# Reordered loads, hyper products and early weight work in the first two stages of a four-layer conditioned block

## The chip, the cores and the metric

One Trainium2 chip, all 8 cores, each running the same program on its own 4 of 32 sequences; nothing passes between the cores. The metric is the device time in microseconds of the slowest core.

## The reference

Input `x` is 32 sequences of 256 tokens by 256 features, `cond` is one vector of 64 per sequence. Four layers follow each other, all in float32:

```python
# layer 0: norm, with a bias row made from the condition
out = (x - mean) * rsqrt(var + 1e-5) * weight + bias
x = (out + tanh(cond @ lin_w.T + lin_b)[:, None]) * weight + bias
# layer 1: attention (16 heads of 16) and a gated feed-forward of 1024
ada(x, g, b) = (cond @ g.T) * rmsnorm(x) + cond @ b.T
x = x + (cond @ attn_alpha.T) * attention(ada(x, ...), W_q, W_k, W_v, W_o)
x = x + (cond @ ffn_alpha.T) * ((silu(h @ gate_w.T) * (h @ hidden_w.T)) @ out_w.T + out_b)   # h = ada(x, ...)
# layer 2: an adapter whose two matrices are made from the condition ("hyper")
Wd_b = Wd + 0.1 * (cond @ Wdd.T + bdd)      # 128 x 256 for each sequence
Wu_b = Wu + 0.1 * (cond @ Wdu.T + bdu)      # 256 x 128 for each sequence
x = x + relu(x @ Wd_b.T + bd) @ Wu_b.T + bu
# layer 3: gated, with 8-bit activations and ternary down weights
u = (x * (cond @ norm_w.T + 1) * rsqrt(mean(x*x) + 1e-6)) @ up_w.T
h = val * gelu(gate)                        # val, gate = split(u)
x = x + quant8(h) @ ternary(down_w).T
```

`Wdd` and `Wdu` together are 16 MB, and every core reads them whole.

## The kernel before

Each engine's program is written out by hand, with semaphores; nothing is scheduled by a planner. Every engine runs `iteration(i, ...)` for i = -1 to 5, and the sequences go through a pipeline: in iteration i the front (norm, q, k and v) works on sequence a = i+1, the head pairs on i, the layer-1 feed-forward, the adapter and layer 3's products on b = i-1, and the last product and the output on c = i-2. "Stage 0" here is iteration 0 (pairs of sequence 0, front of sequence 1) and "stage 1" is iteration 1, which also holds the first feed-forward. An iteration begins with slots 3 to 11 (`EARLY` to `SLOTS`-1), one head pair in each, and ends with a part without slots (`to_features(M1, xs)`, the transposes of the attention output, `qk_project`, `out_project`, `v_project`, the first pairs of the next sequence). Engines take their instructions strictly in order, so the place of a step in an engine's program is its priority.

Float32 products are made from three passes over a high part (float32r) and a low part: for every weight ScalarE writes `_hi`, and VectorE or GpSimd writes `_lo` = loaded - hi (`projection_low`, `out_low`, `hidden_weight_low`, `up_low`, `low`).

**Hyper products.** The 16 MB come as 16 loads of 1 MB (`hyper_load(n)`) into three buffers `hload`; load n waits until product n-3 is done. `hyper_fill(n)` on TensorE multiplies load n (8 matmuls), `hyper_copy(n)` on VectorE moves the result to `hout`, and SyncE stores two of them at a time (4 DMAs, `hyper_store`). The fills stand at fixed places: 0 to 4 in iteration -1, 5 to 8 in slots 5, 7, 9 and 11 of iteration 0, 9 to 12 at its end, 13 to 15 in slots 5, 6 and 7 of iteration 1 (`FILL_AT`). Two of the buffers and `hout` lie where the layer-3 weights `wup` go, so `wup` is loaded only when all 16 are stored (`hyper_all_stored`).

**Queues.** All large loads are issued by SyncE, one after the other, among waits. In iteration -1 it issues x, the small weights, `wqkv`, load 0, `wdn` (the down weights), loads 1 and 2; then it waits for the gate rows, stores them, and issues `wo` and load 3. In iteration 0 come loads 4 and 5, `wgh` (2 MB, gate and hidden) in two chunks among loads 6 and up to 12; in iteration 1 loads 13 to 15 with `wout` behind them, then `wup`.

**Ternary work.** `down_mean` (VectorE), `down_sum` (TensorE), `down_quantise`, `down_cut` and `down_trits` (VectorE) turn `wdn` into `wdq`; all stand in iteration -1.

Of the kernel before, what the change touches and what calls it, by code (L numbers as in the profile page):

```python
# [62 lines left out]
def main_block(nc, ctx, d, t):  # L63
# [101 lines left out]
    half = sb("half", [P, T])  # L165
    warm = sb("warm", [P, 1])
# [7 lines left out]
    def bank(name, n):  # L174
# [25 lines left out]
        first_full c0_first w_loaded table_warm lin_loaded first_steps  # L200
# [10 lines left out]
    FILL_AT = {(0, 5): 5, (0, 7): 6, (0, 9): 7, (0, 11): 8, (1, 5): 13, (1, 6): 14, (1, 7): 15}  # L211
    FILLS_BEFORE_FFN = 13
# [15 lines left out]
    UP_AT = {10: (0, 1), 11: (2, 3)}  # L228
# [14 lines left out]

    def fill_bank(n):

        return M1 if n in (13, 15) else M0
# [54 lines left out]
    def _(sp):  # L301
# [36 lines left out]
        def setup_loads(i):  # L338

            if i == -1:  # L340
                sp.dma_start(small[:, SEQS + D:SMALL], d["small"][:, SEQS + D:SMALL]).then_inc(s["small_loaded"], 16)
                sp.dma_start(t["w2"][:, :], d["ln_w"].partition_broadcast(P)).then_inc(s["w_loaded"], 16)
                sp.dma_start(t["ident_bd"][:, :], d["ident_bd"]).then_inc(s["ident_loaded"], 16)
                whole("wqkv")
                hyper_load(0)
                sp.dma_start(wdn.rearrange("p (k n) -> p k n", k=FT), d["wdn"].rearrange("(k p) n -> p k n", p=P)
                             ).then_inc(s["wdn_loaded"], 16)
                hyper_load(1)
                hyper_load(2)
            if i == 1:  # L350
                hyper_run(range(13, 16))
                whole("wout")
                hyper_run(range(16, 17))
                sp.dma_start(deltas[:, :, :], d["deltas"]).then_inc(s["deltas_loaded"], 16)
                hyper_run(range(17, FILLS + len(hload)))

        def setup_rest(i):

            if i == -1:
                sp.wait_ge(s["row_steps"], 5)  # L360
                sp.dma_start(d["rows"], rows[:, :, :]).then_inc(s["rows_stored"], 16)
                whole("wo")
                hyper_run(range(3, 4))
            if i == 0:
                hyper_run(range(4, 6))
                chunk("wgh", 0)
                hyper_run(range(6, 7))
                chunk("wgh", 1)
                hyper_run(range(7, 13))
# [7 lines left out]
        def iteration(i, front, pairs, ffn, tail):  # L377
# [31 lines left out]
            if tail:  # L409
# [4 lines left out]
        sp.wait_ge(s["out_stored"], 16 * SEQS)  # L414

    @block.tensor
    def _(pe):
# [90 lines left out]
        def values(i, g):  # L508
# [3 lines left out]
            if g == 0:  # L512
                after(pe, s["y_ready"], at(i, 1, 0))
            if g == 2:
# [17 lines left out]
        def column_products():  # L532
# [3 lines left out]
            for v in range(5):  # L536
                for k in range(K):
                    c = (2 * v + k) * SEQS
                    mm = pe.matmul(S[:, 0, c:c + SEQS], colw[:, v, k * P:(k + 1) * P], cond1[0:C, :], start=True,
# [14 lines left out]
        def hyper_fill(n):  # L554
# [8 lines left out]
            if n == 13:  # L563
                pe.wait_ge(s["hf_ready"], 2)
            if n == 14:
# [6 lines left out]
        def hidden_tile(b, pairs, tail, f, halves=(0, 1)):  # L572
# [4 lines left out]
            if b == 0 and f in (3, 4):  # L577

                pe.wait_ge(s["hyper_copied"], FILLS - 4 + f)
# [61 lines left out]
        def last_output(c):  # L641
# [4 lines left out]
            pe.wait_ge(s["h3_ready"], at(c, 4, 4))  # L646
# [124 lines left out]
        def iteration(i, front, pairs, ffn, tail):  # L771
            a, b, c = i + 1, i - 1, i - 2
            for slot in range(EARLY, SLOTS):
# [33 lines left out]
                if pairs and slot < PAIRS + 3:  # L807
                    key_scores(i, slot - 3)
                if tail and pairs and slot == TAIL_AT:
# [37 lines left out]
            if i == 0:  # L847
                hyper_fill(9)
# [8 lines left out]
            if front:  # L857
                if a == 0:
                    pe.wait_ge(s["wqkv_lo"], K)
                    pe.wait_ge(s["col_steps"], 2)  # L860
# [33 lines left out]
            if i == 0:  # L894
                hyper_fill(10)
# [6 lines left out]
            if front:  # L902
                v_project(0, (1,))
                v_project(1, (0, 1)).then_inc(s["v_full"], 1)
                pair_in(a, 0)
            if i == 0:
                hyper_fill(11)
# [26 lines left out]
            if a <= 1:  # L934
                hyper_fill(4 if a == 0 else 12)
# [10 lines left out]
        column_products()  # L946

        pe.wait_ge(s["ident_copied"], 2)
# [5 lines left out]
    def _(act):  # L954
        A = nc.scalar.activation

        def setup():
# [9 lines left out]
            A(rows[:, 0, :], OB[0:SEQS, 0, 0:D], ACT.Tanh).then_inc(s["tanh_ready"], 1)  # L967
            act.wait_ge(s["ident_loaded"], 16)
            nc.scalar.copy(t["ident_r"][:, :], t["ident"]).then_inc(s["ident_copied"], 1)
            nc.scalar.copy(t["ident_b"][:, :], t["ident"]).then_inc(s["ident_copied"], 1)  # L970
            act.wait_ge(s["first_full"], 1)
            nc.scalar.copy(c0[:, :], ST[:, 0, 0:D]).then_inc(s["c0_first"], 1)

        def projection_high(k):

            act.wait_ge(s["wqkv_loaded"], 16)
            nc.scalar.copy(t["wqkv"][0][:, k, :], loaded["wqkv"][:, k, :]).then_inc(s["wqkv_hi"], 1)
# [6 lines left out]
        def hidden_weight_high(n):  # L984

            if n == 0:

                act.wait_ge(s["rows_stored"], 16)
                act.wait_ge(s["col_steps"], 2)
# [88 lines left out]
        def iteration(i, front, pairs, ffn, tail):  # L1078
            a, b, c = i + 1, i - 1, i - 2
            for slot in range(EARLY, SLOTS):  # L1080
# [15 lines left out]
                if tail and not ffn and slot == TAIL_AT:  # L1096

                    act.wait_ge(s["hqt_full"], at(c, 2, 2))
# [15 lines left out]
                if a == 0 and slot == PAIRS + 1:  # L1114
# [5 lines left out]
                    projection_high(0)  # L1120
# [7 lines left out]
                if i == 1 and slot == 9:  # L1128
                    high("wout")
# [3 lines left out]
                if front and slot == PAIRS + 3:  # L1133
# [5 lines left out]
                    if a == 0:  # L1139
                        projection_high(1)  # L1140
            if i == 1:
                up_high(4)
                up_high(5)
# [39 lines left out]
            if i == -1:  # L1183
                high("wo")
            if front:
# [72 lines left out]
    def _(dve):  # L1258
        dve.memset(half[:, :], -0.5).then_inc(s["init_dve"], 1)
        dve.memset(eps[:, :], EPS_RMS).then_inc(s["init_dve"], 1)  # L1260
        dve.memset(v_ext[:, :, :, :], 1.0).then_inc(s["init_dve"], 1)

        def setup():
# [6 lines left out]
            setup_conditions()  # L1270
# [32 lines left out]

        def setup_columns():

            dve.wait_ge(s["colw_full"], 1)
            cps = S[:, 0, 0:10 * SEQS].rearrange("p (v b) -> p v b", b=SEQS)
            cview = cols[:, :, :].rearrange("p b v -> p v b")
# [613 lines left out]
```

## Time and profile before

| | us |
|---|---|
| three runs | 319.92, 320.31, 323.83 (median 320.31) |
| the profiled execution | 318.77 |
| its slowest core (4), first to last instruction | 317.0 |
| the other cores | 311.3 to 316.9 |
| TensorE busy on core 4 | 271.2 (86%) |
| mean granted TensorE clock | 0.962 |

The profiled execution's own time is 1.8 us above the span of its slowest core. All rows below are from core 4 of it unless a row names another core, and times within it count from the span's start.

### The profile page before, as it was taken

How to read it: one execution, taken by the hardware profiler on the slowest of the kernel's cores; microseconds unless marked ns; L12 is line 12 of the kernel's file. 1: busy time of each engine (PE TensorE's matmuls, PEld its weight loads, DVE VectorE, ACT ScalarE, POOL GpSimd, SP SyncE). 2: the span in 40 equal slices, each digit the busy share in tenths (PEclk: the TensorE clock that was granted, in tenths of full speed). 3: DMA queues.
4: the chain of work that ended last, by engine and by line, in shares of the span. 5: the costliest groups of instructions: out<-in, count | busy, mean ns of one | idle time of the engine just before them, and what ended most of it. 6: DMA issues, size and time to landing. Idle time of an engine off the chain costs nothing.

```text
span 317.0 us, 5404 instructions; the slowest of 8 cores (311.3 to 317.0 us)
## 1 busy us (share of the span) xinstructions
PE 271.2 (86%) x2048; PEld 208.9 (66%) x2048; DVE 192.6 (61%) x402; ACT 173.0 (55%) x357; POOL 89.7 (28%) x102
## 2 busy tenths in 40 slices
PE   1498289939888995899998999999999979999994
PEld 0444145416566685788786889877778957899872
DVE  1779546705776835454899726468974235883475
ACT  2334236765576584856586665667756334644422
POOL 4101000475202194953012551120303115044200
PEclk9999857987999997999999999999999999999999
DMA  6987899873997276021000001100000020000000
GB/s 138 333 281 210 239 333 310 273 269 86 177 319 239 62 87 248 0 88 48 1 2 0 35 2 30 41 16 0 3 33 2 2 64 2 2 1 0 2 33 33
DMA packets 10245, 32.03 MB, mean 101 GB/s; under 512 B 1250, under 2 KB 4899, under 8 KB 7660
## 3 DMA queue, kind: packets, MB, share of 16 engines
q1 hardware_dynamic: 9990, 31.62, 33.6%
q8 instruction: 16, 0.26, 0.3%
q10 hardware_dynamic: 230, 0.08, 0.1%
q14 instruction: 9, 0.07, 0.1%
HBM read 29.58 MB, written 2.11 MB: 100 GB/s over the span
## 4 chain that ended last, share of the span: by engine, by line
PE 62%; DVE 12%; DMA 11%; ACT 5%; POOL 4%; issue 3%; SPq 1%; ACTq 0%; DVEq 0%; POOLq 0%
PE M L435 16%; PE TB L424 4%; DMA hload<-in_hyper 4%; PE ST L435 4%; DMA wup_in<-in_wup 4%; PE M L568 3%; PE OB L435 3%; PE S L473 3%; PE OB L518 3%; PE S L424 3%; PE ST L504 3%; PE TB L461 3%; PE OB L424 2%; DVE mx L1369 2%; DMA cond_dup<-in_cond_dup 2%
## 5 line engine op out<-in xcount | busy, mean ns | idle before, releaser
L1782 POOL TENSOR_TENSOR hl<-hf,hh 128x256 fp32r<-128x256 f32 x32 | 24.5, 768 | 80.1 <-ACT hh L1028 79.9
L1369 DVE TENSOR_REDUCE mx<-S 128x4 f32<-128x1024 f32 x32 | 39.0, 1218 | 5.7 <-PE S L473 5.6
L1105 ACT ACTIVATE probs<-ST 128x1024 f32<-128x1024 f32 x32 | 32.9, 1028 | 0.9 <-PE ST L504 0.4
L435 PE MATMUL M<-bh,wgh_hi 128*128 128x256 f32 x96 | 27.2, 306 | 0.0
L568 PE MATMUL M<-hload,cond 128*32 128x512 f32 x128 | 19.8, 694 | 8.3 <-DMA hload<-in_hyper 7.0
L435 PE MATMUL M<-bh,wgh_lo 128*128 128x256 f32 x96 | 24.7, 279 | 0.0
L1016 ACT CAST kq_t<-TB 128x256 fp32r<-128x256 f32 x32 | 11.9, 370 | 22.5 <-PE TB L488 22.3
L1547 DVE SCALAR_TENSOR_TENSOR gp<-th,M 128x256 f32<-128x256 f32 x24 | 10.1, 419 | 21.3 <-ACT th L1091 21.3
L1011 ACT CAST kq_t<-TB 128x512 fp32r<-128x512 f32 x32 | 18.8, 587 | 6.7 <-PE TB L461 6.5
L1759 POOL TENSOR_TENSOR r<-v,half 128x2 f32<-128x2 f32 x15 | 10.5, 700 | 40.0 <-DVE v L1581 39.2
L424 PE MATMUL TB<-wout_hi,hh 128*128 128x256 f32 x56 | 17.4, 311 | 4.4 <-issue 3.2
L435 PEld LDWEIGHTS M<-bh,wgh_hi 128*128 128x128 f32 x96 | 18.0, 187 | 4.6 <-issue 2.1
L435 PE MATMUL M<-bl,wgh_hi 128*128 128x256 f32 x96 | 19.1, 280 | 0.0
L1358 DVE COPY hout<-M 128x512 f32<-128x512 f32 x16 | 11.0, 688 | 13.1 <-PE M L568 13.0
L473 PE MATMUL S<-kq_t 64*128 64x256 f32 x128 | 16.1, 330 | 3.3 <-DVE mx L1369 2.4
L435 PEld LDWEIGHTS M<-bh,wgh_lo 128*128 128x128 f32 x96 | 18.1, 188 | 0.0
L518 PE MATMUL OB<-probs,v_ext 128*32 128x256 f32 x256 | 17.1, 385 | 1.1 <-ACT probs L1105 1.1
L1091 ACT ACTIVATE th<-M 128x256 f32<-128x256 f32 x24 | 9.2, 385 | 15.9 <-PE M L435 15.9
L1028 ACT CAST hh<-hf 128x256 fp32r<-128x256 f32 x32 | 13.0, 406 | 7.1 <-DVE hf L1553 7.0
L504 PE MATMUL ST<-kq_t 64*128 64x256 f32 x128 | 16.7, 340 | 0.2 <-ACT probs L1105 0.2
L473 PEld LDWEIGHTS S<-kq_t 64*128 64x128 f32 x128 | 10.4, 197 | 9.5 <-issue 4.9
L424 PE MATMUL TB<-wout_hi,hl 128*128 128x256 f32 x56 | 16.4, 292 | 0.0
(279 smaller groups left out, 763.6 us busy)
## 6 DMA issues: line engine op xcount, KB each, us to landing
hload<-in_hyper SPq DMA_DIRECT2D x16, 1024.0 KB, 10.4
wgh_in<-in_wgh SPq DMA_DIRECT2D x2, 1024.0 KB, 17.2
wup_in<-in_wup SPq DMA_DIRECT2D x2, 1024.0 KB, 12.5
xin<-in_x SPq DMA_DIRECT2D x4, 256.0 KB, 5.5
wdn<-in_wdn SPq DMA_DIRECT2D x1, 1024.0 KB, 17.5
hyp_scratch<-hout SPq DMA_DIRECT2D x32, 32.0 KB
frow<-rows_scratch SPq DMA_DIRECT2D x4, 256.0 KB, 3.4
wout_in<-in_wout SPq DMA_DIRECT2D x1, 1024.0 KB, 12.7
```

Source lines behind the costliest of these rows:

```text
L424: mm = pe.matmul(out, left(x, k), right(y, k), start=(start and k == 0 and n == 0), stop=(stop and k == chunks - 1 and n == len(PASSES) - 1))
L435: mm = pe.matmul(out, left(x, k), right(y, k), start=(step == 0 and k == 0 and n == 0), stop=(step == 1 and k == chunks - 1 and n == len(p ...
L473: mm = pe.matmul(S[:, h, tt * L:(tt + 1) * L], q_t[own, p % KV_BUFS, tt * P:(tt + 1) * P], k_t[own, p % KV_BUFS, :], start=True, stop=True)
L504: mm = pe.matmul(ST[:, h, kb * L:(kb + 1) * L], k_t[own, p % KV_BUFS, kb * P:(kb + 1) * P], q_t[own, p % KV_BUFS, :], start=True, stop=True)
L518: mm = pe.matmul(OB[32 * j:32 * j + 32, 0, (g % 2) * L:(g % 2 + 1) * L], v_ext[:, kb, 4 * g + j, :], probs[:, (2 * g + j // 2) % P_BUFS, j ...
L568: mm = pe.matmul(fill_bank(n)[g * GROUP:(g + 1) * GROUP, :], cond2[:, :], hload[buf][:, g, :], start=True, stop=True)
L1011: nc.scalar.copy(kq_t[:, buf, :], TB[:, 0, :]).then_inc(s["kq_ready"], 1)
L1016: nc.scalar.copy(q_t[:, p % KV_BUFS, :], TB[:, 0, 0:L]).then_inc(s["qm_ready"], 1)
L1028: nc.scalar.copy(hh[:, f, :], hf[:, f % 2, :]).then_inc(s["hh_ready"], 1)
L1105: A(probs[:, p % P_BUFS, :, :, :].rearrange("p h k q -> p (h k q)"), ST[:, :, :].rearrange("p h n -> p (h n)"), ACT.Exp, scale=SCORE_SCALE ...
L1369: dve.tensor_reduce(mx[:, :, 2 * p:2 * p + 2], S[:, :, :].rearrange("p h (t n) -> p t h n", t=T), AX.X, ALU.max).then_inc(s["max_ready"], 1)
L1782: pool.tensor_tensor(hl[:, f, :], hf[:, f % 2, :], hh[:, f, :], ALU.subtract).then_inc(s["hl_ready"], 1)
```

## The change

- **Loads.** `wdn` goes behind loads 1 and 2 and `wo`; loads 3 and 4 are issued with the first group, ahead of x of the second sequence and of the wait for the gate rows; load 5 comes behind that wait. `wout` moves from iteration 1 to the middle of iteration 0's loads (behind load 9).
- **Hyper products.** One more in iteration 0: slots 4, 6, 8, 9 and 11 hold 5 to 9, its end holds 10 to 13, and slots 5 and 6 of iteration 1 hold 14 and 15. Fill 2 goes behind `v_project`.
- **Condition products.** Of the 10 column products (20 matmuls) 4 stay ahead of the first transposes; 6 go behind `qk_project(1)`. The row products and the gate rows go behind `v_project`, and the first `pair_in` waits for them.
- **Norm.** VectorE's condition work goes behind the first norm. `wqkv` is split in three pieces; ScalarE makes the first `_hi` piece ahead of the first squares, and the identity casts come later.
- **Ternary work** moves to iteration 0, slots 9 to 11 and behind them.
- **Weights.** GpSimd's `hidden_weight_low` 0 to 2 leave slots 9 to 11 of iteration 0 and go behind the slots. `wout`'s `_hi` moves to iteration 0. `wup`'s `_hi` pieces start in slot 9 of iteration 1 and not 10.
- **Tail.** The last activation half is scaled half by ScalarE, half by VectorE; the first transposes there wait for the third and not the fourth gated part; the last output is stored as two DMAs.

The diff, cut to its core:

```diff
-    FILL_AT = {(0, 5): 5, (0, 7): 6, (0, 9): 7, (0, 11): 8, (1, 5): 13, (1, 6): 14, (1, 7): 15}
+    FILL_AT = {(0, 4): 5, (0, 6): 6, (0, 8): 7, (0, 9): 8, (0, 11): 9, (1, 5): 14, (1, 6): 15}
...
-    UP_AT = {10: (0, 1), 11: (2, 3)}
+    UP_AT = {9: (0, 1), 10: (2, 3), 11: (4, 5)}
+    UP_LOW_AT = {9: (0,), 10: (1,), 11: (2, 3)}
...
+    PROJECTION_PIECES = ((slice(0, 1), slice(0, 2 * D)), (slice(1, 2), slice(0, 2 * D)),
+                         (slice(0, K), slice(2 * D, 3 * D)))
...
                 whole("wqkv")
-                hyper_load(0)
+                for n in range(3):
+                    hyper_load(n)
+                whole("wo")
                 sp.dma_start(wdn.rearrange("p (k n) -> p k n", k=FT), d["wdn"].rearrange("(k p) n -> p k n", p=P)
                              ).then_inc(s["wdn_loaded"], 16)
-                hyper_load(1)
-                hyper_load(2)
+                hyper_run(range(3, 5))
             if i == 1:
-                hyper_run(range(13, 16))
-                whole("wout")
-                hyper_run(range(16, 17))
+                hyper_run(range(14, 16))
                 sp.dma_start(deltas[:, :, :], d["deltas"]).then_inc(s["deltas_loaded"], 16)
-                hyper_run(range(17, FILLS + len(hload)))
+                hyper_run(range(16, FILLS + len(hload)))
...
                 sp.wait_ge(s["row_steps"], 5)
                 sp.dma_start(d["rows"], rows[:, :, :]).then_inc(s["rows_stored"], 16)
-                whole("wo")
-                hyper_run(range(3, 4))
+                hyper_run(range(5, 6))
             if i == 0:
-                hyper_run(range(4, 6))
+                hyper_run(range(6, 7))
                 chunk("wgh", 0)
-                hyper_run(range(6, 7))
+                hyper_run(range(7, 8))
                 chunk("wgh", 1)
-                hyper_run(range(7, 13))
+                hyper_run(range(8, 10))
+                whole("wout")
+                hyper_run(range(10, 14))
...
+            if tail and c == SEQS - 1:
+                for tt in range(T):
+                    sp.wait_ge(s["out_ready"], at(c, 2, tt + 1))
+                    sp.dma_start(rows_of(d["out"][c])[:, tt, :], out_t[:, tt, :]).then_inc(s["out_stored"], 16)
...
                 pe.wait_ge(s["xs_ready"], at(a, 2, 2))
+                if i == 0:
+                    pe.wait_ge(s["abs_steps"], 2)
                 to_features(M1, xs).then_inc(s["xt_full"], 1)
                 if a == 0:
                     hyper_fill(0)
-                    row_products()
...
                 hyper_fill(1)
-                down_sum()
             if front:
                 qk_project(1)
             if a == 0:
-                hyper_fill(2)
+                column_products(range(2, 5))
...
                 v_project(1, (0, 1)).then_inc(s["v_full"], 1)
+                if a == 0:
+                    row_products()
+                    hyper_fill(2)
+                    pe.wait_ge(s["row_steps"], 4)
+                    pe.wait_ge(s["ident_copied"], 2)
                 pair_in(a, 0)
...
+            act.wait_ge(s["wqkv_loaded"], 16)
+            projection_high(0)
...
-                if i == 1 and slot == 9:
-                    high("wout")
...
+            if i == 0:
+                high("wout")
             if front:
                 act.wait_ge(s["v_full"], at(a, 1, 1))
...
+                if i == 0 and slot == 9:
+                    down_mean()
+                if i == 0 and slot == 11:
+                    down_quantise()
+                    down_cut()
...
-                if i == 0 and slot in HIDDEN_AT:
-                    hidden_weight_low(HIDDEN_AT[slot])
...
+                if i == 1 and slot in UP_LOW_AT:
+                    for n in UP_LOW_AT[slot]:
+                        up_low(n)
+            if i == 0:
+                for n in range(HIDDEN_PIECES - 1):
+                    hidden_weight_low(n)
```

## Rows read from the trace of the kernel before

**Rows 1.** Spans and granted TensorE clock of two cores.

```profile
core 4: 317.0 us, clock 0.962
core 6: 311.3 us, clock 0.967
```

**Rows 2.** The longest TensorE waits, 34 to 132 us: us, times, longest.

```profile
PE M L568 <- DMA hload<-in_hyper: 7.0, 1, 7.0
PE M L444 <- ACT xs L1137: 4.6, 1, 4.6
PE TB L424 <- issue: 3.2, 1, 3.2
```

**Rows 3.** The chain that ended last: start, us, what.

```profile
13.18 4.36 PE S L539 x20
...
26.97 13.66 DMA hload<-in_hyper
...
63.22 0.90 ACT xs L1004 x4
...
65.12 4.67 POOL wgh_lo L1740 x2
...
70.75 0.92 ACT xs L1137 x2
...
112.16 11.42 DMA wup_in<-in_wup
...
128.47 0.69 POOL hl L1782
...
131.64 0.89 PE S L845 x8
```

**Rows 4.** Windows: length; PE, PEld, DVE, ACT, POOL busy; clock, DMA share, GB/s.

```profile
0.00:34.00 34.00, 20.89 (x108) 11.89 (x108) 22.83 (x55) 11.77 (x25) 6.66 (x10) 1.00 0.79 229
...
41.00:51.00 10.00, 9.19 (x54) 5.25 (x46) 4.88 (x7) 4.83 (x8) 0.00 (x0) 0.50 0.99 324
...
130.00:317.00 187.00, 175.92 (x1335) 147.51 (x1333) 118.48 (x247) 105.45 (x226) 49.89 (x62) 1.00 0.06 19
```

**Rows 5.** TensorE in order: start, us, operation.

```profile
29.39 0.29 PE L461 MATMUL TB<-ident_r,k_st 128*128 128x128 f32 x2
...
59.77 1.06 PE L568 MATMUL M<-hload,cond 128*32 128x512 f32 x8
...
72.62 1.91 PE L845 MATMUL S<-ident_bd,o_t 128*128 128x128 f32 x8
```

**Rows 6.** ScalarE in order; in brackets the idle time ahead and what ended it.

```profile
62.30 1.02 ACT L1105 ACTIVATE probs<-ST 128x1024 f32<-128x1024 f32 x1
...
64.01 1.03 ACT L992 CAST wgh_hi<-wgh_in 128x1024 fp32r<-128x1024 f32 x1
...
83.27 0.59 ACT L1187 COPY v_ext<-ST 128x512 f32<-128x512 f32 x1 [2.86 <-PE ST L424]
...
117.03 1.90 ACT L982 CAST wout_hi<-wout_in 128x2048 fp32r<-128x2048 f32 x1
```

**Rows 7.** DMA issues: count, KB each, us to landing.

```profile
wqkv_in<-in_wqkv SPq DMA_DIRECT2D x1, 768.0 KB, 10.7
```

**Rows 8.** VectorE in order: the mean, two hyper copies, the tail.

```profile
22.77 2.27 DVE L1328 TENSOR_REDUCE wsum<-wdn 128x1 f32<-128x2048 f32 x1
...
103.49 0.69 DVE L1358 COPY hout<-M 128x512 f32<-128x512 f32 x1
...
107.40 0.69 DVE L1358 COPY hout<-M 128x512 f32<-128x512 f32 x1
...
311.47 0.48 DVE L1451 TENSOR_SCALAR h<-h,qs 128x512 f32<-128x512 f32 x1
```

**Rows 9.** GpSimd in order, with its idle time ahead.

```profile
75.54 2.75 POOL L1740 TENSOR_TENSOR wgh_lo<-wgh_in,wgh_hi 128x1024 fp32r<-128x1024 f32 x1 [2.50 <-ACT wgh_hi L992]
...
124.29 1.28 POOL L1747 TENSOR_TENSOR wup_lo<-wup_in,wup_hi 128x512 fp32r<-128x512 f32 x1 [4.66 <-ACT wup_hi L999]
```

More of the change, by code:

```diff
@@ L408, in iteration @@
             setup_rest(i)
-            if tail:
+            if tail and c < SEQS - 1:
                 sp.wait_ge(s["out_ready"], at(c, 2, 2))
                 sp.dma_start(rows_of(d["out"][c]), out_t[:, :, :]).then_inc(s["out_stored"], 16)
+            if tail and c == SEQS - 1:
+                for tt in range(T):
+                    sp.wait_ge(s["out_ready"], at(c, 2, tt + 1))
+                    sp.dma_start(rows_of(d["out"][c])[:, tt, :], out_t[:, tt, :]).then_inc(s["out_stored"], 16)
         every(iteration)
-        sp.wait_ge(s["out_stored"], 16 * SEQS)
+        sp.wait_ge(s["out_stored"], 16 * (SEQS + T - 1))
     @block.tensor
@@ L513, in values @@
                 after(pe, s["y_ready"], at(i, 1, 0))
+            if i == 0 and g == 0:
+                pe.wait_ge(s["col_steps"], 3)
             if g == 2:
@@ L530, in row_products, with column_products @@
             pe.matmul(TB[0:SEQS, 0, :], cond1[0:C, :], roww, start=True, stop=True).then_inc(s["roww_full"], 1)
-        def column_products():
+        def column_products(weights):
             pe.wait_ge(s["small_loaded"], 16)
-            for v in range(5):
+            for v in weights:
                 for k in range(K):
-                    c = (2 * v + k) * SEQS
-                    mm = pe.matmul(S[:, 0, c:c + SEQS], colw[:, v, k * P:(k + 1) * P], cond1[0:C, :], start=True,
+                    c = D + (2 * v + k) * SEQS
+                    mm = pe.matmul(OB[:, 0, c:c + SEQS], colw[:, v, k * P:(k + 1) * P], cond1[0:C, :], start=True,
                                    stop=True)
@@ L576, in hidden_tile @@
                 pe.wait_ge(s["hyper_copied"], FILLS_BEFORE_FFN)
-            if b == 0 and f in (3, 4):
-                pe.wait_ge(s["hyper_copied"], FILLS - 4 + f)
+            if b == 0 and f == 3:
+                pe.wait_ge(s["hyper_copied"], FILLS)
             if b == 0 and f % 2 == 0:
@@ L808, in iteration @@
                     key_scores(i, slot - 3)
+                if i == 0 and slot == 10:
+                    down_sum()
                 if tail and pairs and slot == TAIL_AT:
@@ L934, in iteration @@
             if a <= 1:
-                hyper_fill(4 if a == 0 else 12)
+                hyper_fill(4 if a == 0 else 13)
             if ffn:
@@ L945, in _ @@
         first_shift()
-        column_products()
-        pe.wait_ge(s["ident_copied"], 2)
+        column_products(range(2))
+        pe.wait_ge(s["ident_loaded"], 16)
         pe.wait_ge(s["init_dve"], 3)
@@ L967, in setup, with identities @@
             A(rows[:, 0, :], OB[0:SEQS, 0, 0:D], ACT.Tanh).then_inc(s["tanh_ready"], 1)
+            act.wait_ge(s["first_full"], 1)
+            nc.scalar.copy(c0[:, :], ST[:, 0, 0:D]).then_inc(s["c0_first"], 1)
+            act.wait_ge(s["wqkv_loaded"], 16)
+            projection_high(0)
+        def identities():
             act.wait_ge(s["ident_loaded"], 16)
@@ L970, in setup, with projection_high @@
             nc.scalar.copy(t["ident_b"][:, :], t["ident"]).then_inc(s["ident_copied"], 1)
[L971 to L977, printed above, removed]
+        def projection_high(n):
+            k, cols_ = PROJECTION_PIECES[n]
+            nc.scalar.copy(t["wqkv"][0][:, k, cols_], loaded["wqkv"][:, k, cols_]).then_inc(s["wqkv_hi"], 1)
         def high(name):
@@ L1448, in last_quantised @@
             dve.wait_ge(s["quant_steps"], at(c, 5, 5))
-            for n in range(2):
+            dve.tensor_scalar(h3[:, 1, 0:512], h3[:, 1, 0:512], qs[:, 1:2], ROUND, ALU.mult, ALU.add
+                              ).then_inc(s["hr_ready"], 1)
+            for n, (scaled, value) in enumerate((("hr_ready", at(c, 2, 2)), ("late_scaled", 1))):
                 own = slice(n * 512, (n + 1) * 512)
-                dve.tensor_scalar(h3[:, 1, own], h3[:, 1, own], qs[:, 1:2], ROUND, ALU.mult, ALU.add
-                                  ).then_inc(s["hr_ready"], 1)
-                dve.wait_ge(s["hr_ready"], at(c, 2, n + 2))
+                dve.wait_ge(s[scaled], value)
                 dve.tensor_scalar(hq[:, 1, own], h3[:, 1, own], ROUND, QMAX, ALU.subtract, ALU.min
@@ L1520, in first_input @@
                 dve.tensor_tensor(xf[:, tt, :], xf[:, tt, :], c0[:, :], ALU.add).then_inc(s[ready], 1)
-            for k in range(K):
-                projection_low(k)
+            setup_conditions()
+            projection_low(0)
             setup_columns()
+            projection_low(1)
         def iteration(i, front, pairs, ffn, tail):
@@ L1529, in iteration @@
                     maximum(i, slot - 1)
-                if i == 1 and slot in (10, 11):
-                    out_low(slot - 10)
+                if i == 1 and slot in (9, 10):
+                    out_low(slot - 9)
+                if i == 0 and slot == 9:
[3 more added lines that the diff above has]
+                    down_cut()
                 if (i, slot) in FILL_AT:
@@ L1703, in iteration @@
             if a <= 1:
-                hyper_copy(4 if a == 0 else 12)
+                hyper_copy(4 if a == 0 else 13)
             if ffn:
@@ L1804, in iteration @@
                     pool.tensor_tensor(hyp[:, :], hyp[:, :], base[:, :], ALU.add).then_inc(s["hyp_ready"], 1)
-                if i == 1 and slot in UP_AT:
-                    up_low(slot - 10)
                 if front and slot == PAIRS - 1:
@@ L1824, in iteration @@
             if i == 1:
-                for n in range(2, UP_PIECES):
+                for n in range(4, UP_PIECES):
                     up_low(n)
```

81 lines of the change are left out of this document (44 added, 37 removed).

## The prediction

> **What bounds the kernel now.** I began with the cores: the slowest spans 317.0 us, the fastest 311.3 at nearly the same clock [rows 1]. The windows show where the work is one-sided: from 130 us to the end TensorE is busy 175.92 of 187.00 us at full clock, with the DMA engines at 0.06 [rows 4]. Nothing there is touched but the tail, so what the change can win lies ahead of 130 us. There TensorE's own waits name three holes: 7.0 us for one hyper load, 4.6 us for the scaled input `xs`, 3.2 us at the first output products of the feed-forward [rows 2]. The chain says what stands behind each: load 4 takes 13.66 us from its issue at 26.97; two `wgh_lo` pieces on GpSimd (4.67 us) stand in front of the small root that `xs` needs; and stage 1 hangs on the `wup` load (11.42 us) and the GpSimd steps behind it, the last `hl` of which starts at 128.47 [rows 3]. The first hole costs clock too: behind it TensorE works for 10 us at a granted 0.50, which is 1.2 GHz [rows 4].
>
> **The beginning.** Ahead of the first transposes the column products fall from 20 to 8 matmuls, from 4.36 to 1.74 us [rows 3]; but ScalarE now waits for `wqkv` in front of the squares. That load is issued near 2.5 us, in the same place as before, and takes 10.7 us [rows 7], so with the first `_hi` piece of about 0.6 us the squares start near 13.8. The first projection starts about 1 us sooner (0 to 2.6, the removed matmuls whole). Behind it new work stands ahead of the first `pair_in`, which was at 29.39 [rows 5]: the other 12 column matmuls at 2.6 us. The row products and fill 2 were ahead of it before and still are, but `pair_in` now also waits for the gate rows made from the row products. I put it at 30.7. From there to where TensorE stopped it took 26.97 + 13.66 - 7.0 - 29.39 = 4.3 us [rows 2, 3, 5], so fill 4 begins at 35.0 and not at 40.6. Load 4 is now issued near 23.5, as soon as fill 1 is done, with 0.5 MB less ahead of it (x of the second sequence and two broadcasts); it lands at 31 to 33. The 7.0 us wait goes, 5.6 us are won here, and at full clock the slots up to 51 us need some 2.7 us less.
>
> **What is late next: the loads.** These 8 us can't all be kept, as the fills now stand closer together. Load 5 waits for fill 2 and for SyncE's wait on the gate rows (near 31), so the DMA engines run dry until about 33. From there to the end of load 8 lie six transfers of 1.05 MB (hyper loads and `wgh`), x, two broadcasts and one store: 6.95 MB. At 324 GB/s, the rate of the window in which the engines are busy at 0.99 [rows 4], that is 21.4 us; with 1 to 2 us for the broadcasts it ends at 56 us. Fill 8 now stands in slot 9, which TensorE would reach at about 52.5. It waits 3.5 us (0 to 6). The fill in that slot began at 59.77 [rows 5]: **3.8 us** are won at this point.
>
> The Trainium skill's "DMA: Bandwidth & Descriptors" (Bandwidth) puts a core's share of HBM at about 358 GB/s with both cores of a pair streaming; an estimate by that has the load land near 54 and the stall near 1.5 us, which makes the sum 2 us larger. The window of 324 GB/s lies below it.
>
> **GpSimd in stage 0.** From the exponential at 62.30 to `xs` ready at 71.67 are 9.4 us [rows 3, 6]. Without `wgh_lo` in front of the root ScalarE's own order is left: two exponentials of 1.02, squares 0.90, three `wgh_hi` of 1.03, `xs` 0.92, together 7.0 [rows 3, 6]. That gives **2.4 us**, not 4.6: ScalarE is late next. The moved `wgh_lo`, 2.3 us each, run at the end of the stage, where GpSimd has no other work until the next root at 85; without that cover they would cost their own 7 us. VectorE takes the mean (2.27 us [rows 8]) and two shorter steps over the same tile in slots 9 to 11, where it idles; they end about when `xt` is wanted, so I take 0, with 1 us as the bound. `wout_hi` (1.90) fits into ScalarE's 2.86 us wait for the value projection [rows 6]; 0 as long as `wout` has landed, which its place behind load 9 gives.
>
> One `wgh_lo` took 2.75 us and the first two 2.34 each [rows 3, 9]. "SBUF — State Buffer" of the Trainium skill (Who interferes with whom) says that GpSimd and VectorE operations that share ports block each other; the ternary steps now run beside the moved pieces and could stretch them by such amounts, off the path.
>
> **Clock.** The transposes at 72.62 took 1.91 us, those of the next stage 0.89 [rows 3, 5]; with a shorter hole ahead I count **0.6 us** (0 to 1.3).
>
> **Stage 1.** The last hyper copy stands one slot earlier: in times of before at 103.49 and not 107.40 [rows 8]. From the end of that copy to the landing of `wup` were 123.58 - 108.09 = 15.5 us (stores, hyp, load [rows 3, 8]), so `wup` lands at 119.7, 3.9 us sooner. But ScalarE asks for it in slot 9, at 117.0 where `wout_hi` stood [rows 6], and waits 2.7 us; exponential and tanh are queued behind. Then GpSimd has four `up_low` of 1.28 ahead of the last `hl` where it had two, three `hl` of 0.69, the hyp sum (as long as an `up_low`) and a root of about 1 us [rows 3, 9]: 9.5 us from its first start near 120.4, so the last `hl` ends near 130.0, and not at 129.16. The 3.9 us are spent, and the stage **loses 0.9 us** (from a loss of 4 to a gain of 3). The 3.2 us hole [rows 2], in which `wout_lo` was late, becomes a wait for an earlier `hl`.
>
> **Tail.** One VectorE scaling of 0.48 us [rows 8] goes beside ScalarE, the transposes start sooner, the last DMA is half as large: **0.6 us** (0 to 1).
>
> **Sum.** 3.8 + 2.4 + 0.6 - 0.9 + 0.6 = 6.5 us. The profiled execution took 318.77; 318.77 - 6.5 = 312.3. The median of the runs is 1.5 above it; I take about half of that and forecast 313.0.
>
> **Rivals.** (1) *The loads keep up.* Core 6, with the same work, spans 5.7 us less [rows 1], so a better supply exists. If fill 8 waits for nothing, 3.5 us more are won: 309. Against it: the DMA engines were already at 0.99 for those 324 GB/s. (2) *Stage 1 gives it back.* Loads 14 and 15 stand behind x and two broadcasts of the third sequence. If the last copy comes no earlier for that, or `wup` needs longer, as load 4 did with 13.66 us, ScalarE stands in slot 9 for 5 to 7 us, and each of them passes through GpSimd's full row. With 3.9 us lost: 317. For it: this load is on the chain already [rows 3]. (3) *Slower.* The early loads run at the 229 GB/s of the first 34 us [rows 4]. Then load 8 takes 30.3 us and lands with the broadcasts at 65, 5 us after the old fill in its slot, and load 10, 3.4 MB later, at 79.8, where the fill in its place began behind the transposes at 74.5 [rows 5]. GpSimd's 2.4 us hide under that. 5.3 + 0.9 - 0.6 makes it 5.6 us slower: 324. It decides once load 8 lands after about 62. Against it: the first 34 us hold SyncE's waits, not only a slow link. (4) *The order changes nothing that is waited for*: `xs` and load 4 are held by something else, the holes of rows 2 stay, 319.
>
> **Chances.** The sum's own case (309.5 to 316) 0.45, of which 0.25 lies beyond 2%; rival 1 0.25; rival 2 0.2; rival 3 0.05; rival 4 0.05. A change of 2% (6.4 us) is about what a measurement of this kernel can tell from none. Faster by over 2% 0.50, within 2% 0.45, slower 0.05. The range takes in rivals 1 and 2 with their bounds: 307 to 319.
>
> **What would show it.** Right: no load wait at fill 4, which begins near 35; a load wait of 2 to 5 us at the fill of slot 9 in stage 0; `xs` ready 7 us after the exponential ahead of it; ScalarE waiting for `wup` in slot 9 of stage 1; the transposes of stage 1's attention output at about 125 and not 131.64 [rows 3]. The prediction is wrong if TensorE waits for loads nowhere in stage 0, if ScalarE's wait for `wup` exceeds 5 us, or if the first `pair_in` comes after 33.

## Result and the profile after

The changed kernel takes 324.78 us (median of 20 runs, 323.08 to 328.24), the kernel before 319.89 us (20 runs on the same chip). The ratio is 1.0149, with a 95% interval of 1.013 to 1.0167: slower by 1.5%, 4.9 us. The forecast was 313.0 with a range of 307 to 319, so it missed on the other side. The page is of the slowest core again, now core 2; its execution took 324.69 us. Three spans:

```profile
core 2: 322.9 us, clock 0.963
core 3: 315.5 us, clock 0.968
core 4: 322.8 us, clock 0.947
```

TensorE's own waits between 28 and 140 us, the answer to [rows 2] (columns: us in total, times, longest):

```profile
PE M L579 <- DMA hload<-in_hyper: 6.7, 2, 3.5
PE TB L433 <- POOL hl L1821: 4.6, 3, 1.8
PE ST L453 <- DVE o_tok L1649: 3.4, 1, 3.4
...
PE M L579 <- DVE hout L1391: 2.4, 1, 2.4
PE M L453 <- ACT xs L1163: 1.6, 1, 1.6
```

The wait for `xs` has gone from 4.6 to 1.6 us, as meant. The load wait is as large as before, now in two pieces and later. Two waits for VectorE are new, 3.4 and 2.4 us. What VectorE did then is seen on its own row and on GpSimd's (start, us, operation; in brackets the idle time ahead):

```profile
68.88 3.05 DVE L1371 TENSOR_SCALAR wdn<-wdn,wrec 128x2048 f32<-128x2048 f32 x1
71.96 3.26 DVE L1376 TENSOR_SCALAR wdn<-wdn 128x2048 f32<-128x2048 f32 x1
75.15 0.68 DVE L1391 COPY hout<-M 128x512 f32<-128x512 f32 x1
75.75 2.78 DVE L1381 TENSOR_SCALAR wdq<-wdn 128x2048 bf16<-128x2048 f32 x1
78.45 0.98 DVE L1396 TENSOR_SCALAR xt<-M,cols 128x256 f32<-128x256 f32 x2
...
68.47 8.98 POOL L1779 TENSOR_TENSOR wgh_lo<-wgh_in,wgh_hi 128x1024 fp32r<-128x1024 f32 x3
```

Quantise, cut and trits (`wdn` twice, then `wdq`) take 9.1 us here. They stand beside the three moved `wgh_lo`, and `xt` queues behind them. GpSimd's pieces take 2.99 us on average (8.98 for three), against 2.34 for the first two before [rows 3].

The supply, in windows of 4 us (length, the busy times, clock, DMA share, GB/s), and the chain over the same stretch:

```profile
32.00:36.00 4.00, 3.33 (x28) 1.30 (x29) 3.00 (x5) 1.48 (x3) 0.00 (x0) 1.00 0.34 31
...
40.00:44.00 4.00, 3.74 (x32) 2.23 (x32) 2.84 (x6) 2.94 (x5) 0.00 (x0) 1.00 0.99 62
...
48.00:52.00 4.00, 2.50 (x16) 0.79 (x20) 0.49 (x1) 0.00 (x0) 0.00 (x0) 0.50 0.99 311
...
80.00:84.00 4.00, 3.56 (x11) 2.98 (x12) 2.27 (x5) 1.62 (x3) 2.37 (x1) 0.50 0.82 302
```

```profile
32.97 0.48 PE TB L470 x4
...
37.00 1.04 PE M L579 x8
...
43.69 19.68 DMA hload<-in_hyper
...
63.42 1.06 PE M L579 x8
```

The first `pair_in` comes at 32.97 and fill 4 at 37.00 without a load wait; but load 8 lands at 63.4, where 56 was forecast. From 40 to 44 us the DMA engines are busy at 0.99 and move 62 GB/s. Stage 1 ends so:

```profile
124.50 1.28 POOL wup_lo L1786
...
133.07 0.69 POOL hl L1821
...
138.23 1.62 PE S L859 x8
```

Against [rows 3] the last `hl` is 4.6 us late and the transposes 6.6 us; `xt` was 5.6 us late already, as its row in the kernel before shows:

```profile
72.87 0.99 DVE L1363 TENSOR_SCALAR xt<-M,cols 128x256 f32<-128x256 f32 x2 [7.15 <-PE M L444]
```

Behind these transposes nothing more is lost.

One core can mislead: cores of one kernel differ by 5 us or more. So this table gives, beside the time, the median over all eight profiled cores of two starts: the first `xt` of the second sequence, and the attention transposes of stage 1 (`S<-o_t`). Both are read from each core's rows in order.

| kernel | median us | `xt` | transposes, stage 1 |
|---|---|---|---|
| before | 319.89 | 71.7 | 129.6 |
| after | 324.78 | 74.9 | 134.7 |
| e1 lows after ternary | 317.80 | 69.2 | 127.7 |
| e2 ternary early | 318.74 | 69.2 | 128.9 |
| e3 before, lows moved | 316.91 | 68.6 | 125.7 |
| e8 e3, ternary late | 320.79 | 72.2 | 131.9 |
| e4b before, stage-1 part | 324.80 | 71.7 | 132.9 |
| e5 e1, broadcasts later | 318.76 | 65.8 | 127.5 |
| e6 e1, two up lows | 315.83 | 69.9 | 127.1 |
| e7 e1, stage 1 undone | 317.19 | 69.8 | 126.0 |
| e10 e6, distinct rows | 313.87 | 67.9 | 124.2 |
| e11 e6, load 5 first | 316.39 | 70.7 | 126.7 |
| e12 e6, tail undone | 317.06 | 69.3 | 125.4 |

The medians from e1 on, and all ratios, leave out the runs in which a die's clock was lowered; that leaves out e4 (335.37 us, so its kernel was run again as e4b), and of the kernel before beside e1 to e4 it leaves two runs, 321.63 and 322.01 us. e1 to e4 ran together, so did e5 to e8, and so did e10 to e12 with e4b; a ratio is taken to the kernel before of the same group. That kernel has a median of 319.89 us in its 20 runs, 321.8 beside e1 to e4, 320.3 beside the other two groups, so a difference across groups can be off by up to 2 us.

### The profile page after: what moved, and what is told of

It reads as the page before. It is cut to its first block, busy times and chain, and to the rows that moved or that the text cites. A ratio compares the mean times of both kernels' runs of the same rounds, so it can differ in the third digit from the quotient of the medians.

```text
span 322.9 us, 5413 instructions; the slowest of 8 cores (315.5 to 322.9 us)
## 1 busy us (share of the span) xinstructions
PE 273.8 (85%) x2048; PEld 210.7 (65%) x2048; DVE 196.3 (61%) x404; ACT 173.9 (54%) x359; POOL 91.6 (28%) x102
## 4 chain that ended last, share of the span: by engine, by line
PE 63%; DVE 11%; DMA 10%; POOL 6%; ACT 5%; issue 4%; SPq 1%; DVEq 0%; POOLq 0%; ACTq 0%
PE M L444 15%; DMA hload<-in_hyper 6%; PE ST L444 5%; PE TB L433 5%; PE S L433 5%; DMA wqkv_in<-in_wqkv 4%; PE M L579 3%; PE OB L444 3%; PE OB L529 2%; PE S L482 2%; PE OB L433 2%; PE TB L470 2%; PE ST L513 2%; PE ST L433 2%; POOL wup_lo L1786 2%
## 5 line engine op out<-in xcount | busy, mean ns | idle before, releaser
L529 PE MATMUL OB<-probs,v_ext 128*32 128x256 f32 x256 | 18.9, 416 | 0.0
L482 PE MATMUL S<-kq_t 64*128 64x256 f32 x128 | 15.2, 315 | 3.1 <-DVE mx L1402 2.4
L433 PE MATMUL TB<-wout_lo,hh 128*128 128x256 f32 x56 | 16.3, 291 | 0.0
L1802 POOL TENSOR_TENSOR v<-ss,eps 128x2 f32<-128x2 f32 x11 | 2.2, 196 | 48.8 <-ACT bs L1028 33.1
```

The lines of the kernel that those rows point to most:

```text
L433: mm = pe.matmul(out, left(x, k), right(y, k), start=(start and k == 0 and n == 0), stop=(stop and k == chunks - 1 and n == len(PASSES) - 1))
L482: mm = pe.matmul(S[:, h, tt * L:(tt + 1) * L], q_t[own, p % KV_BUFS, tt * P:(tt + 1) * P], k_t[own, p % KV_BUFS, :], start=True, stop=True)
L529: mm = pe.matmul(OB[32 * j:32 * j + 32, 0, (g % 2) * L:(g % 2 + 1) * L], v_ext[:, kb, 4 * g + j, :], probs[:, (2 * g + j // 2) % P_BUFS, j ...
```

## Experiments: the ternary steps beside the lows

**e1.** One wait on GpSimd: its pieces start when VectorE has finished the trits.

```diff
             if i == 0:
+                pool.wait_ge(s["down_steps"], 3)
                 for n in range(HIDDEN_PIECES - 1):
                     hidden_weight_low(n)
```

> The kernel after, but GpSimd's three wgh_lo of stage 0 wait until VectorE has finished the ternary steps, so the two never run beside each other. Theory A (GpSimd's fp32 work and VectorE's ternary steps block each other, and that puts about 4.7 us of VectorE time ahead of xt): quantise, cut and trits take 1.29, 1.66 and 1.22 us as in the kernel before, not 3.05, 3.26 and 2.78; modulated xt starts near 73.5 instead of 78.45; 3 to 5 us of the 5.9 us by which the kernel after ends later come back, if the later lows are not wanted before the feed-forward: about 320 to 321. Theory B (the steps are slow for another reason, such as their place behind an unfinished PSUM read or the sum's bank): the durations stay near 3 us and the time stays at 324.8 or grows by 1 to 2 us, as the lows come later.

317.8 us: 7.0 us come back, more than the 3 to 5 expected, and the kernel is faster than both. VectorE's row on its slowest core:

```profile
66.24 1.29 DVE L1371 TENSOR_SCALAR wdn<-wdn,wrec 128x2048 f32<-128x2048 f32 x1
67.56 1.23 DVE L1376 TENSOR_SCALAR wdn<-wdn 128x2048 f32<-128x2048 f32 x1
...
69.30 1.22 DVE L1381 TENSOR_SCALAR wdq<-wdn 128x2048 bf16<-128x2048 f32 x1
70.44 0.99 DVE L1396 TENSOR_SCALAR xt<-M,cols 128x256 f32<-128x256 f32 x2
```

The same three instructions take 3.74 us instead of 9.09: 5.35 us of blocking, all ahead of `xt`. Theory A holds, and theory B, by which they stay near 3 us each, falls. (On three of the eight cores of the changed kernel quantise keeps its 1.29 us; the other two steps are stretched on all eight.) The rest is mostly clock. After the holes at `xt` the granted clock of the changed kernel is 0.50 (1.2 GHz) from 80 to 84 us, and the first projection group takes 4.42 us where it takes 3.06 here. The chains of the changed kernel and of e1 show that group:

```profile
81.55 4.42 PE S L433 x12
```

```profile
73.58 3.06 PE S L433 x12
```

5.35 and 1.36 are 6.7 of the 7.0 us. The medians agree: `xt` comes 5.7 us sooner, the transposes 7.0. That the sum comes out so closely is partly luck, as the 7.0 us compare two groups of runs: by the distance of each to the kernel before of its own group, e1 gains 4.9 + 4.0 = 8.9 us.

**e3 and e8** are the mirror: the kernel before with the lows moved, then the ternary steps moved as well.

```diff
# e3: the loop stands behind the slots on GpSimd, as in the change
-                if i == 0 and slot in HIDDEN_AT:
-                    hidden_weight_low(HIDDEN_AT[slot])
# e8 = e3 and
+                if i == 0 and slot == 9:
+                    down_mean()
+                if i == 0 and slot == 11:
+                    down_quantise()
+                    down_cut()
...
+            if i == 0:
+                down_trits()
...
```

> The kernel before with one thing changed: the three wgh_lo of stage 0 stand behind the slots on GpSimd. The prediction's step gives 2.4 us for this alone: xs ready 7.0 us after its exponential instead of 9.4, time 317.5 (ratio 0.992 to 0.994). Rival: the time goes into the next wait (otok, the lows beside VectorE's attention_by_token), and the end moves by under 1 us: 319 to 320.

> The mirror of e1: the kernel of e3_before_lows_moved with the ternary steps put where the changed kernel has them (mean in slot 9, quantise and cut in slot 11, trits behind the slots), nothing else. Theory A (ternary steps beside the lows ahead of xt are what made the changed kernel slow): quantise or cut, and trits, take about 3 us each, xt starts 4 to 6 us later than in e3, and the time is 4 to 6 us above e3: 321 to 323. Rival (the loss needs the new order of loads and fills, which squeezes the end of the slots): under 2 us above e3.

e3 takes 316.91 us, 3.0 below the kernel before in its 20 runs and 4.7 or more below the two beside it; `xt` starts 3.1 us sooner. So the lows alone are worth the 2.4 us that the prediction gave them, or more. e8 is back at a ratio of 1.0011 (0.9983 to 1.0039): the ternary steps lose 3.9 us by these medians and 5.3 by the distances to the kernel before beside each, `xt` comes 3.6 us later than in e3 and the transposes 6.2, with no new order of loads at all. On its slowest core:

```profile
68.80 1.29 DVE L1341 TENSOR_SCALAR wdn<-wdn,wrec 128x2048 f32<-128x2048 f32 x1
70.12 3.27 DVE L1346 TENSOR_SCALAR wdn<-wdn 128x2048 f32<-128x2048 f32 x1
...
73.92 2.78 DVE L1351 TENSOR_SCALAR wdq<-wdn 128x2048 bf16<-128x2048 f32 x1
...
68.55 1.57 POOL L1766 TENSOR_TENSOR r<-v,half 128x2 f32<-128x2 f32 x1
69.22 9.69 POOL L1747 TENSOR_TENSOR wgh_lo<-wgh_in,wgh_hi 128x1024 fp32r<-128x1024 f32 x3
```

Here quantise kept its 1.29 us, GpSimd's small root took 1.57 instead of 0.70 and ended with it, and VectorE's next step lost 2 us beside the first `wgh_lo`. So the two take turns, and it isn't always VectorE that waits. Of VectorE's two-port modes beside GpSimd the Trainium skill says in "SBUF — State Buffer" (Who interferes with whom): "Whoever issues first gets the shared pair for the whole instruction". The rows of the large pieces agree: `wgh_lo` at 68.47 in the changed kernel starts ahead of quantise at 68.88, which is stretched. The root's don't: its record starts 0.25 us ahead of quantise's, and still it was the one stretched. When an instruction takes the port isn't in the records, and that these steps ran in such a mode isn't shown.

**e2.** The ternary steps early, in slots 4, 6, 7 and 8.

```diff
...
-                if i == 0 and slot == 9:
+                if i == 0 and slot == 4:
                     down_mean()
-                if i == 0 and slot == 11:
+                if i == 0 and slot == 6:
                     down_quantise()
+                if i == 0 and slot == 7:
                     down_cut()
+                if i == 0 and slot == 8:
+                    down_trits()
...
```

> The kernel after, with the four ternary steps in slots 4, 6, 7 and 8 of stage 0 on VectorE (and the sum on TensorE in slot 5) instead of slots 9, 11, 11 and behind the slots. Theory A (what counts is that these steps don't stand beside the lows and ahead of xt): the work is hidden under the slots, xt starts at 72 to 73, and 5 to 6 us come back: 319 to 320. Theory B (VectorE has no room in the slots; the steps delay hyper copies and maxima by their 6.4 us wherever they stand): TensorE waits for VectorE in slots 4 to 9, and the time stays at 323 to 326. If load supply alone sets the end of the slots, the steps cost nothing there as TensorE waits for fills 6 and 8 anyway.

318.74 us and `xt` at 69.2, as in e1. Two different ways of keeping the two apart give nearly the same time, and VectorE's own 6.4 us of ternary work cost little in slots in which TensorE waits for loads: e2 is 0.9 us above e1, with four runs each, whose ranges overlap.

## Experiments: the loads

**e5.** The two broadcasts behind load 8 and load 9, on top of e1.

```diff
-                hyper_run(range(8, 10))
+                hyper_run(range(8, 9))
+                sp.wait_ge(s["rows_stored"], 16)
+                sp.dma_start(c0[:, :], d["rows"][1, 0, :].partition_broadcast(P)).then_inc(s["c0_loaded"], 16)
+                hyper_run(range(9, 10))
+                sp.dma_start(alpha[:, :], d["rows"][0, 1, :].partition_broadcast(P)).then_inc(s["alpha_loaded"], 16)
...
```

> The kernel of e1_lows_after_ternary, and the two same-row broadcasts issued near 35 us (c0 of the second sequence, alpha of the first) are issued behind load 8 and load 9. Theory (the two broadcasts hold the DMA engines for about 3 us at 62 GB/s between 36 and 44 us, and load 8 lands that much later): load 8 lands near 58 instead of 60.8, TensorE's load waits fall from 7.0 us to about 4, and the kernel is 2 to 3 us faster than e1. Rival (the gap belongs to the link or to the order of stores on SyncE's queue, the broadcasts only share it): load waits stay at 6 to 7 us and the time within 1 us of e1. A small loss is possible if y waits for alpha, which then lands about 2 us after load 9 is issued.

```profile
40.00:44.00 4.00, 3.02 (x28) 1.78 (x28) 3.38 (x5) 3.11 (x5) 0.00 (x0) 1.00 0.97 305
...
52.00:56.00 4.00, 1.50 (x14) 0.52 (x6) 3.97 (x4) 1.40 (x3) 0.47 (x1) 1.00 1.04 267
56.00:60.00 4.00, 3.40 (x18) 1.21 (x22) 0.74 (x2) 0.65 (x2) 0.37 (x1) 0.57 0.95 185
```

The gap at 40 us fills up (305 GB/s), `xt` comes 3.4 us sooner in the medians, and a new gap opens at 56 us. TensorE's load waits don't fall to 4 us, they grow to 7.7 in all, 4.1 of them behind 64 us at a later load, and the transposes of stage 1 are where they were (127.5, in e1 127.7). The time is 318.76 us against 317.80, and the ratio to the kernel before 0.9944 (0.9904 to 0.9984), so e5 gains nothing on e1 and may lose. The theory was right on where the time goes, wrong on what moving it is worth: the debt moves to load 10.

**e10.** On top of e6 (below), the same two DMAs read 128 different rows of `x` instead of one row 128 times. The values of the two rows are wrong in it.

```diff
-                    sp.dma_start(c0[:, :], d["rows"][a, 0, :].partition_broadcast(P)
+                    sp.dma_start(c0[:, :], rows_of(d["x"][0])[:, 0, :] if a == 1
+                                 else d["rows"][a, 0, :].partition_broadcast(P)
...
-                sp.dma_start(alpha[:, :], d["rows"][i, 1, :].partition_broadcast(P)
+                sp.dma_start(alpha[:, :], rows_of(d["x"][0])[:, 1, :] if i == 0
+                             else d["rows"][i, 1, :].partition_broadcast(P)
```

> The kernel of e6_two_up_lows, but the two broadcasts issued near 35 us (c0 of the second sequence, alpha of the first) read 128 different rows of x instead of 128 times the same row; packets, bytes, order and issues are the same, the values of these two rows are wrong. Theory (many packets that read the same 1 KB of DRAM hold all DMA engines: share 0.84 to 0.99 at 34 to 62 GB/s between 40 and 44 us): the window 36 to 44 us goes to 270 to 330 GB/s, load 8 lands 3 to 5 us sooner, the load waits of stage 0 fall from about 6 us to 2 or 3, and the kernel is 2 to 4 us faster than e6. Rival 1 (it is the small size of the packets or the start of the engines after a dry spell): windows and waits as in e6. Rival 2 (the supply gets better, but the slots are held by VectorE and ScalarE): the waits fall and the end moves by under 1 us.

e6, its base, and then e10, the same windows:

```profile
36.00:40.00 4.00, 3.61 (x30) 1.96 (x30) 3.23 (x6) 2.08 (x5) 0.00 (x0) 1.00 1.11 223
40.00:44.00 4.00, 3.01 (x28) 1.78 (x28) 3.37 (x5) 3.10 (x5) 0.00 (x0) 1.00 0.84 34
```

```profile
36.00:40.00 4.00, 3.64 (x30) 2.12 (x32) 3.59 (x6) 1.63 (x4) 0.00 (x0) 1.00 1.05 321
40.00:44.00 4.00, 3.28 (x30) 1.81 (x28) 3.21 (x4) 3.42 (x6) 0.00 (x0) 1.00 0.95 211
```

In these 8 us 2.13 MB arrive in place of 1.03 (the rates by 4 us each). SyncE shows the same jam: the four stores ahead of the next load.

```profile
35.95 6.49 SPq L330 DMA_DIRECT2D hyp_scratch<-hout  x4
```

```profile
36.58 2.12 SPq L330 DMA_DIRECT2D hyp_scratch<-hout  x4
```

One core could mislead here too. From 34 to 44 us the eight cores of e10 move 235 to 315 GB/s and those of e6 150 to 207. The transposes of stage 1 come 2.9 us sooner in the medians, the time is 2.0 us shorter (0.9799, 0.9754 to 0.9843, against 0.9843, 0.9803 to 0.9883 for e6; the intervals overlap). TensorE's load waits up to 85 us fell from 4.9 to 4.4 us only (medians of the cores), not to 2 or 3. So what these two DMAs read is the cause of the gap, which is shown; on the whole kernel it is worth between 0 and 3 us, at best the lower half of the 2 to 4 expected. The edit changes two things at once: the row is no longer repeated, and it comes from `x` and not from `rows`, which SyncE has just stored. That it is the repetition is likely and not shown apart.

**e11.** On top of e6, load 5 ahead of SyncE's wait for the gate rows.

```diff
+                hyper_run(range(5, 6))
                 sp.wait_ge(s["row_steps"], 5)
                 sp.dma_start(d["rows"], rows[:, :, :]).then_inc(s["rows_stored"], 16)
-                hyper_run(range(5, 6))
```

> The kernel of e6_two_up_lows with load 5 issued ahead of SyncE's wait for the gate rows and of the store of the rows, not behind it. Theory (load 5 stands behind that wait, and the DMA engines are idle from 30 to 33 us for it): load 5 goes out near 31 instead of 32.4, and every later load lands 1 to 1.5 us sooner; 1 us faster than e6 or a little more. Rival (its buffer, that is fill 2, is free only then): under 0.5 us.

316.39 us against 315.83: nothing won. The load goes out at 31.52 instead of 32.40 (the slowest core of each), but the store of the rows, now behind it, takes 4.5 us on the chain instead of 1.7, and `c0` is issued at 36.47 instead of 33.92. The rival wins, for another reason than it gave.

## Experiments: stage 1 and the tail

**e4 and e4b** are one kernel, the one before with only the stage-1 part; only e4b's time can be used.

```diff
-    UP_AT = {10: (0, 1), 11: (2, 3)}
+    UP_AT = {9: (0, 1), 10: (2, 3), 11: (4, 5)}
+    UP_LOW_AT = {9: (0,), 10: (1,), 11: (2, 3)}
...
-                hyper_run(range(7, 13))
+                hyper_run(range(7, 9))
+                whole("wout")
+                hyper_run(range(9, 13))
```

> The kernel before with the stage-1 part alone: wout loaded behind load 8, its high part at the end of stage 0, its low part in slots 9 and 10, up_high two pieces a slot from slot 9, four up_low in slots 9 to 11. The last hyper copy stays where it was, so wup lands no earlier. Prediction's step (GpSimd's row of work behind the landing sets the last hl, four up_low stand ahead of it instead of two): ScalarE waits in slot 9 for a wup that lands near 123.6, 5 to 7 us, and the end moves out by 2 to 5 us: 322 to 325. Rival (the rearrangement is free, as TensorE hangs on the last hl only, and the wout load ahead merely shifts): 319 to 320; or a gain of 1 to 2 us, as the wait for wout_lo goes.

> The same kernel as e4_before_stage1 once more, for runs that can be compared: the kernel before with the stage-1 part alone. From e7_stage1_undone, which cost e1 nothing either way, under 1 us is to be expected; by the row on GpSimd (four wup_lo ahead of the last hl) 2 to 3 us slower than before; by the prediction's own figures with wup landing no earlier, up to 5 us slower.

324.80 us, ratio 1.0117 (1.0089 to 1.0146), 3.7 us slower: a loss in the range that the prediction's step gives when the last copy comes no earlier. ScalarE's wait is in its answer, 3.3 us rather than the 5 to 7 of the expectation, and TensorE's behind it:

```profile
ACT wup_hi L1000 <- DMA wup_in<-in_wup: 3.3, 1, 3.3
```

```profile
PE TB L425 <- POOL hl L1780: 5.4, 3, 3.6
```

**e7** undoes this part in e1 (the same lines, backwards).

> The kernel of e1_lows_after_ternary with the stage-1 part undone (wout loaded in stage 1, its high part in slot 9, low part in slots 10 and 11; up_high and up_low as in the kernel before). If the prediction's step was right (stage 1 loses 0.9 us to the new row), this one is about 1 us faster than e1. If the stage-1 part of the change in truth gains (its load of wout out of the way of wup), this one is 1 to 4 us slower than e1: wup then takes 11 us and not 8.

317.19 against 317.80 us. From `xt` to the transposes are 56.2 us in the medians, in e1 58.5, but the time moves by 0.6 us only. With the earlier last copy the part costs 0.6 to 2.3 us, about what the prediction said (0.9).

**e6** leaves two of the four `wup_lo` ahead of the last `hl`.

```diff
-    UP_LOW_AT = {9: (0,), 10: (1,), 11: (2, 3)}
+    UP_LOW_AT = {10: (0,), 11: (1,)}
...
-                for n in range(4, UP_PIECES):
+                for n in range(2, UP_PIECES):
```

> The kernel of e1_lows_after_ternary with two wup_lo ahead of the last hl on GpSimd instead of four (the other six behind it). Theory (GpSimd's full row of work sets the last hl of stage 1): the last hl ends 2.5 us sooner, TensorE's 6.2 us of waits for hl fall to 4 or less, and the stage ends 1.5 to 2.5 us sooner. Rival (the six wup_lo behind come too late for the up product of the feed-forward, or the waits are for the earlier hl, behind the base steps): the end moves by under 0.7 us, or the wait turns up at the up product.

315.83 us, the fastest kernel that does the whole computation, ratio to before 0.9843 (0.9803 to 0.9883). TensorE's waits for `hl` fall from 6.2 to 3.0 us; no wait turns up at the up product. GpSimd's full row bounds this stage, as the theory had it. Its time is 2.0 us below e1's; the medians of the transposes differ by 0.6 only, and the two come from different groups of runs, so the size is less sure than the direction.

**e12** undoes the tail's part in e6: no late scaling on ScalarE, one last DMA.

> The kernel of e6_two_up_lows with the last part of the change undone: the last sequence's second half is scaled by VectorE alone, the first early transposes wait for the last gate again, and the last output goes out in one DMA. The prediction's step gives 0.6 us (0 to 1) to that part: this kernel is 0.6 us slower than e6. Rival: no difference that can be measured (under 0.3 us), as the last DMA's time doesn't depend on its size.

317.06 us, 1.2 slower than e6, with overlapping intervals (0.9866 to 0.9915 against 0.9803 to 0.9883). On the chain the stretch from the last `h` to `out_t` is 5.38 us (306.89 to 312.27) and in e6 5.21 (307.05 to 312.26), so 0.2 us are shown in the trace; the last DMA and the waits for it may hold the rest. The part helps by 0.2 to 1.2 us; the forecast 0.6 lies inside.

## Why the prediction was wrong

**Beginning: right, on the middle core.** Fill 4 has no load wait, and its start is 34.3 us in the median of the cores. On the slowest core everything is 2 us later: `pair_in` at 32.97 where 30.7 was forecast, close to the 33 named as a sign of error.

**Loads: wrong.** The step had load 8 land at 56 and 3.8 us won at slot 9. It landed at 63.4 on the slowest core, past the 62 from which rival 3 was to decide (the load's piece of the chain, 43.69 and 19.68 us long). In the medians the fill of slot 9 starts at 59.7 us, before at 58.6. The mis-sized terms are the two broadcasts, put at "1 to 2 us" by their 0.25 MB, while the DMA engines moved 62 GB/s for 4 us (e10 shows these two DMAs behind it), and the dry stretch around SyncE's wait (31 GB/s from 32 to 36 us). Only the form was right: waits of 3.2 and 3.5 us instead of one of 7.0. Rival 3 had the outcome by another mechanism: the loads weren't slow by 229 GB/s throughout, they stood still at two places. Its 324 us lie beside the measured 324.78 by luck: it gave 5.3 of its 5.6 us of loss to the loads, and e1 takes 7.0 us back without touching one.

**GpSimd: right.** `xs` is ready at 72.0, 6.4 us behind its exponential at 65.63; forecast 7. Alone this part gains 3.0 us or more (e3).

**Ternary work: the step that failed most.** "VectorE ... where it idles; they end about when `xt` is wanted, so I take 0, with 1 us as the bound", and the moved lows could be stretched "off the path". I had both pieces, the durations and the shared port, and charged the block to GpSimd alone. It falls on both sides: 5.35 us on VectorE, directly ahead of `xt`, and the clock behind it. Undoing it is worth 7.0 us (e1); doing it in the kernel before costs 3.9 to 5.3 (e8). The step also counted the mean "and two shorter steps", where three follow it; the third, the trits, stands behind the slots and directly ahead of `xt`. Apart from the blocking the 0 was fair: in e1, on the slowest core, `xt` starts at 70.44 right behind the trits, 0.3 us after TensorE's transposes of `xs` end at 70.13.

**Clock: won and lost again.** The transposes of stage 0 took 1.07 us instead of 1.91 [rows 5]; the projection behind the new holes at `xt` lost 1.36. From its first matmul to the next group it lasts 4.3 to 5.0 us on the eight cores, in the kernel before and in e1 2.9.

**Stage 1: the size about right, the reasons mostly.** `wup` came 6.8 us behind its issue and not 11.42, ScalarE waited 0.7 us and not 2.7. GpSimd's row set the end, as said (e6): from its first `wup_lo` at 124.50 to the end of the last `hl` at 133.76 are 9.3 us, forecast 9.5. The part cost 0.6 to 2.3 us (e7).

**Signs.** None of the three signs of error came: TensorE waited for loads, ScalarE's wait for `wup` stayed under 5 us, the first `pair_in` came at 32.97. They looked at the loads and the beginning; none looked at VectorE ahead of `xt`.

**Sum.** Forecast -6.5, measured +4.9: 11.4 us apart. The ternary block accounts for 7.0 of it. The loads account for most of the rest: 3.8 won became 1.1 lost in the medians. These are not independent terms, and no run isolates the loads' part as a whole; that share is read from the traces only.

## What to carry to other kernels

When work moves to a slot where its engine idles, look at what the neighbour engine runs at that very time. In these traces `tensor_scalar` over 128x2048 float32 in SBUF on VectorE and `tensor_tensor` over 128x1024 on GpSimd didn't overlap, they took turns (1.29, 1.23 and 1.22 us became 3.05, 3.26 and 2.78), while a copy out of PSUM between them kept its 0.68. The engine with the critical instruction queued behind it pays. A single wait that lets the critical one go first can be the best edit in the schedule. And price a broadcast load that stands among large loads from a trace, not by its bytes.

## What was not expected of the hardware

Two DMAs that each read one 1 KB row 128 times can hold the whole supply: they left 34 to 62 GB/s for 4 us at a busy share of 0.84 to 0.99, and SyncE's issue of four small stores took 6.49 us where it took 2.12 with distinct rows. Moved, the gap moves with them (e5); with distinct rows it shrinks to 211 GB/s (e10). It isn't so every time. On core 3 of the changed kernel the same two DMAs leave 146 GB/s or more in every us from 34 to 44, and the broadcast of `alpha` issued alone at 151.53 us on core 2 keeps the DMA engines busy at 0.26 or less while it moves 86 GB/s. So the repeated row alone doesn't make the gap, and its size varies by core. Why it arises isn't shown by any run.
